# Two coupled recurrences: a set of scales for the first 32 steps and another for the rest, and a second layer that ends by halves

## The diff under test

The loads are put in another order: layer 0's weights, the first 32 steps of x in pieces of 8, layer 1's weights, the rest of x. The scales of steps 0 to 31 come from x of those steps alone. The second set, from all of x, is found in slots 2 to 11, beside the recurrences, and the recurrent weights are multiplied by the ratio of the two scales into a second copy (`w_later`), which lies over the raw input weights. Layer 1's input weights are squared, rounded and cut in the first slots, on ScalarE and VectorE instead of GpSimd. The bias is loaded as columns, split by VectorE, turned by TensorE and copied out by ScalarE before ScalarE's first squares; the three-row copies on GpSimd go. From step 120 on, layer 1 goes by halves like layer 0, in layer 0's PSUM banks.

```diff
-TURN1, SPREAD1, TAKE1, ROUND1 = 0, 1, 2, 3
-GROUPS = FIRST, IN1, REC1 = range(3)
-GROUP_SIZE = (3, 1, 1)
+EPOCH, EPOCH_TURN = 32, 10
+SQUARES_REC1, TURN_IN1, TURN_REC1, ROUND_IN1, ROUND_REC1 = 0, 0, 2, 2, 5
+PEAKS = (2, 2, 1, 1, 1, 1, 1, 1, 1, 1)
+RESCALE = (12, 16)
+SECOND_FROM = 5
+GROUPS = FIRST, REC0, IN1, REC1 = range(4)
+GROUP_SIZE, SQUARE_PARTS = (2, 1, 1, 1), (2, 2, 2, 4)
...
-    X_ENDS = [*range(0, T, 16), T - 8, T]
+    PEAK = 8
+    X_ENDS = [*range(0, EPOCH, PEAK), *range(EPOCH, T + 1, 2 * PEAK)]
+    ALONE = T - LAG
+    def pieces(layer, step):
+        return HALVES if layer == 0 or step >= ALONE else (range(K),)
...
@@ sync @@
             load_w(0, W_IN, wz)
             load_w(0, W_REC, wh0)
-            load_w(1, W_IN, wx)
             for n, (begin, end) in enumerate(zip(X_ENDS, X_ENDS[1:])):
+                if begin == EPOCH:
+                    load_w(1, W_IN, wx)
+                    load_w(1, W_REC, wh1)
                 sp.dma_start(x_in[:, begin:end], x[:, begin:end]).then_inc(x_loaded[n], DMA_INC)
-            load_w(1, W_REC, wh1)
...
@@ tensor @@
-            for group in (FIRST, IN1):
-                turn_squares(group)
-                spread_early(group)
-            pe.wait_ge(x_peak_part_made, len(X_ENDS) - 4)
-            keep_warm(WARM)
-            turn_x_peak()
+            for layer in range(2):
+                turn_bias(layer)
+            pe.wait_ge(b_made, 2)
+            turn_squares(FIRST)
+            spread_early(FIRST)
             keep_warm(2)
-            spread_set(0)
+            turn_squares(REC0)
+            keep_warm(4)
+            turn_x_peak(0)
             keep_warm(3)
-            pe.wait_ge(b_step[0], 8)
+            spread_set(0, 0)
+            keep_warm(3)
...
+                    if u >= ALONE:
+                        product_by_halves(1, u)
+                    else:
+                        ...
@@ scalar @@
+            for layer in range(2):
+                act.wait_ge(b_turned, layer + 1)
+                nc.scalar.activation(b_stat[layer][:, :], b_turned_rows[layer], ACT.Copy).then_inc(b_made, 1)
+            for n in range(SQUARE_PARTS[FIRST]):
+                sum_weight_squares(FIRST, 0, W_IN, n)
             act.wait_ge(cond_loaded, DMA_INC)
-            ...
+            for n in range(SQUARE_PARTS[FIRST]):
+                sum_squares(FIRST, COND, n, h_init[:, of(HALVES[n])])
+            sum_weight_squares(REC0, 0, W_REC, 0)
             act.wait_ge(early_made[FIRST], 1)
+            round_w(0, W_IN, 0, early[FIRST][:, W_IN:W_IN + 1], W_PARTS)
+            sum_weight_squares(REC0, 0, W_REC, 1)
+            round_w(0, W_IN, 1, early[FIRST][:, W_IN:W_IN + 1], W_PARTS)
+            sum_weight_squares(IN1, 1, W_IN, 0)
+            load_scales(0, 0)
...
@@ vector @@
+            def rescale_w(layer, n):
+                ...
+                nc.vector.tensor_scalar(w_part(w_later[layer][n // 2], n % 2), w_part((w_hi, w_lo)[n // 2][layer][W_REC], n % 2),
+                                        ratio[layer][:, :], None, ALU.mult).then_inc(w_later_made[layer], 1)
...
-            for n in range(2, len(X_ENDS) - 1):
-                if n < 2 + W_PARTS:
-                    cut_w(0, W_IN, n - 2, early[FIRST][:, W_IN:W_IN + 1], W_PARTS)
-                find_x_peak_part(n)
-            find_x_cap()
-            find_scales(0)
...
+            first_state(0)
+            sum_parts_of_squares(REC0)
+            cut_w(0, W_IN, 0, early[FIRST][:, W_IN:W_IN + 1], W_PARTS)
+            find_caps(REC0)
+            add_state_cap(0)
+            for n in range(EPOCH // PEAK):
+                find_x_peak_part(n)
+                if n == 1:
+                    cut_w(0, W_IN, 1, early[FIRST][:, W_IN:W_IN + 1], W_PARTS)
+            find_x_peak(0)
+            find_x_cap(0)
+            find_scales(0, 0)
...
+                for n in peaks_of(at):
+                    find_x_peak_part(n)
+                if at == EPOCH_TURN - 1:
+                    find_x_peak(1)
+                if at == EPOCH_TURN:
+                    find_x_cap(1)
+                    for layer in range(2):
+                        find_scales(layer, 1)
...
+                for layer in range(2):
+                    if 0 <= at - RESCALE[layer] < 4:
+                        rescale_w(layer, at - RESCALE[layer])
```

More of the change, by code:

```diff
@@ L55, in cond_recurrences @@
     HALVES = (range(K // 2), range(K // 2, K))
-    PIECES = (HALVES, (range(K),))
-    X_ENDS = [*range(0, T, 16), T - 8, T]
+    PEAK = 8
[3 more added lines that the diff above has]
+        return HALVES if layer == 0 or step >= ALONE else (range(K),)
     def nth(layer, step, piece=None):
-        pieces = len(PIECES[layer])
-        return (step + 1) * pieces if piece is None else step * pieces + piece + 1
+        earlier = 2 * step if layer == 0 else step + max(0, step - ALONE)
+        return earlier + (len(pieces(layer, step)) if piece is None else piece + 1)
     def nth_state(layer, step, piece=None):
-        return nth(layer, step + 1, piece)
+        if step < 0:
+            return len(pieces(layer, step)) if piece is None else piece + 1
+        return len(pieces(layer, -1)) + nth(layer, step, piece)
     def of(blocks):
@@ L93, in cond_recurrences @@
                               for la in range(2)] for name, dt in (("w", F32), ("w_hi", F16), ("w_lo", F16)))
+        w_later = [[w_raw[la][W_IN][:, :, :].bitcast(F16)[:, :, n * K * P:(n + 1) * K * P] for n in range(2)]
+                   for la in range(2)]
         ident = sb("ident", [P, P])
         ones_row = sb("ones_row", [1, P])
-        ones_wide = sb("ones_wide", [P, P])
-        squares = sb("squares", [P, K * K * P // W_PARTS], BF16)
+        ones_wide = sb("ones_wide", [BIAS_PARTS, P])
@@ L100, in cond_recurrences @@
+        squares = sb("squares", [P, K * K * P // 2], BF16)
         square_parts, square_sum, top, field, caps, early_exp, early_bits, early = (
             [sb(f"{name}{n}", [rows, GROUP_SIZE[n], *more], dt) for n in GROUPS]
-            for name, rows, more, dt in (("square_parts", P, (W_PARTS,), F32), ("square_sum", P, (), F32), ("top", 1, (), F32),
+            for name, rows, more, dt in (("square_parts", P, (4,), F32), ("square_sum", P, (), F32), ("top", 1, (), F32),
                                          ("field", 1, (), I32), ("caps", 1, (), F32), ("early_exp", 1, (), I32),
@@ L104, in cond_recurrences @@
                                          ("early_bits", 1, (), I32), ("early", P, (), F32)))
[L105 to L109, removed]
+        x_peak_parts = sb("x_peak_parts", [P, T // PEAK])
+        x_peak, x_top, x_field, x_cap = ([sb(f"{name}{e}", shape, dt) for e in range(2)] for name, shape, dt in (
+            ("x_peak", [P, 1], F32), ("x_top", [1, 2], F32), ("x_field", [1, 2], I32), ("x_cap", [1, 2], F32)))
@@ L120, in cond_recurrences @@
-        b_rest = per_layer(sb, "b_rest", [P, K * P])
-        b_stat = per_layer(sb, "b_stat", [P, K * P], BF16)
-        scale_row = per_layer(sb, "scale_row", [P, P], BF16)
+        cap_sums = per_layer(sb, "cap_sums", [1, 2])
+        sums, set_exp, set_bits, scales, scale_row = (
+            [[sb(f"{name}{la}{e}", shape, dt) for e in range(2)] for la in range(2)] for name, shape, dt in (
+                ("sums", [1, 2], F32), ("set_exp", [1, 4], I32), ("set_bits", [1, 4], I32), ("scales", [P, 4], F32),
+                ("scale_row", [BIAS_PARTS, P], BF16)))
@@ L133, in cond_recurrences @@
         table_out = sb("table_out", [P, 1])
-        acc0 = [[bank(f"acc0_{half}{par}")[:, :].rearrange("p (n g t b) -> p n g t b", n=2, g=2, b=B)
-                 for par in range(2)] for half in range(2)]
+        acc0_bank = [[bank(f"acc0_{half}{par}") for par in range(2)] for half in range(2)]
+        acc0 = [[a[:, :].rearrange("p (n g t b) -> p n g t b", n=2, g=2, b=B) for a in banks] for banks in acc0_bank]
         acc1_bank = [bank(f"acc1_{par}") for par in range(2)]
@@ L210, in nth_piece, with epoch_of, squares_before, peaks_of @@
             return n + 1 - (0 if layer else 2 * CHUNK[0] // PIECE)
+        def epoch_of(step):
+            return int(step >= EPOCH)
+        def squares_before(group):
+            return sum(GROUP_SIZE[n] * SQUARE_PARTS[n] for n in range(group))
+        def peaks_of(at):
+            first = EPOCH // PEAK + sum(PEAKS[:at])
+            return range(first, first + PEAKS[at]) if at < len(PEAKS) else ()
         block = ctx.enter_context(nc.Block())
@@ L284, in where, with w_rec @@
                 return divmod(step, CHUNK[layer]) if step else (1, 0)
+            def w_rec(layer, step, n):
+                return w_later[layer][n] if epoch_of(step) else (w_hi, w_lo)[n][layer][W_REC]
             def product_lo(layer, step, gs, ks):
@@ L290, in product_lo @@
                     for k in ks:
-                        mm = nc.tensor.matmul(acc[:, 0, at, :], w_lo[layer][W_REC][:, k, g * P:(g + 1) * P],
```

(155 more changed lines are left out.)

291 lines of the change are left out of this document (149 added, 142 removed).

## The computation

```python
def _L0_cond_ref(h_t, z, W, b, alpha):
    Wh = W[:, :D]; Wz = W[:, D:]
    leak = 1.0 - alpha
    def step(h, z_t):
        gate = jax.nn.sigmoid(h @ Wh.T + z_t @ Wz.T + b)
        h_new = jnp.tanh(h * leak + gate * z_t)
        return (h_new, h_new)
    ...
def _L1_cond_ref(x, h0, Wx, Wh, b):
    xw = jnp.einsum('ntd,dh->nth', x, Wx) + b
    def step(prev_h, xw_t):
        next_h = jnp.tanh(xw_t + prev_h @ Wh)
        return (next_h, next_h)
    ...
x = x + _L0_cond_ref(cond_1024, x, L0_cond_W, L0_cond_b, L0_cond_alpha)
x = x + _L1_cond_ref(x, cond_1024, L1_cond_Wx, L1_cond_Wh, L1_cond_b)
```

## The kernel as it stood

| | before |
|---|---|
| time, median of 3 runs | 373.4 us (373.2 to 373.58) |
| time of the profiled execution | 375.98 us |
| span of its slowest core | 374.0 us |
| PE busy | 323.5 us (87%) |
| DVE busy | 255.7 us (68%) |
| ACT busy | 248.2 us (66%) |
| POOL busy | 134.4 us (36%) |
| DMA, share of 16 engines, 0 to 30 us | 0.77, 1.00, 0.97 in each 10 us |

### Profiler output for the unedited kernel

One profiled execution on the slowest core, in us unless ns is written; L12 is line 12 of the kernel. 1 busy time (PEld: TensorE's weight loads), 2 busy tenths in 40 slices (PEclk: granted clock), 3 DMA queues, 4 the chain that ended last, 5 costly groups with the idle time before them and its releaser, 6 DMA issues.

```text
span 373.6 us, 23120 instructions; the slowest of 8 cores (367.9 to 374.0 us)
## 1 busy us (share of the span) xinstructions
PE 323.5 (87%) x9947; PEld 310.5 (83%) x9947; DVE 255.7 (68%) x1231; ACT 248.2 (66%) x1178; POOL 134.4 (36%) x350
## 2 busy tenths in 40 slices
PE   0105657899999999999999999999999999999873
PEld 0002545799999999999999999999999999999873
DVE  0297657777777777777777777777777777666521
ACT  4652525577777777777777777777777777776621
POOL 3532027333333333333333333333333333333210
PEclk9999665699999999999999999999999999996665
DMA  7993000000000000000000000000000000000000
GB/s 155 294 329 126 1 2 3 4 5 31 6 31 8 27 10 27 9 25 14 25 12 24 15 21 18 12 23 11 28 10 29 9 29 6 33 4 31 5 32 28
DMA packets 5298, 14.10 MB, mean 38 GB/s; under 512 B 838, under 2 KB 1094, under 8 KB 5196
## 3 DMA queue, kind: packets, MB, share of 16 engines
q1 hardware_dynamic: 4896, 12.59, 10.8%
q10 hardware_dynamic: 300, 0.05, 0.1%
HBM read 8.44 MB, written 4.19 MB: 34 GB/s over the span
## 4 chain that ended last, share of the span: by engine, by line
PE 80%; DVE 9%; DMA 4%; ACT 3%; issue 2%; SPq 1%; ACTq 0%; POOLq 0%; POOL 0%; DVEq 0%
PE acc L301 27%; PE acc L291 26%; PE acc L274 16%; PE acc L276 8%; DMA x_in<-x 4%; PE acc L271 3%; DVE x_peak_parts L545 2%; ACT h L469 1%; DVE z L627 1%; PE gate L237 1%; DVE arg L640 1%; SPq L218 1%; DVE h_parts L648 1%; DVE w_lo_rec L588 1%; DVE w_lo_in L588 1%
## 5 line engine op out<-in xcount | busy, mean ns | idle before, releaser
L291 PE MATMUL acc<-h_parts,w_lo_rec 128*128 128x16 f16 x4096 | 160.2, 170 | 10.0 <-ACT h_parts L474 5.3
L301 PE MATMUL acc<-h_parts,w_hi_rec 128*128 128x32 f16 x4096 | 155.9, 178 | 0.3
L627 DVE TENSOR_REDUCE z<-acc 128x64 f32<-128x128 f32 (+1 forms) x381 | 93.3, 246 | 83.3 <-PE acc L301 62.4
L291 PEld LDWEIGHTS acc<-h_parts,w_lo_rec 128*128 128x128 f16 x4096 | 136.0, 97 | 14.4 <-ACT h_parts L474 7.3
L301 PEld LDWEIGHTS acc<-h_parts,w_hi_rec 128*128 128x128 f16 x4096 | 130.2, 97 | 0.8 <-DVE h_parts L648 0.2
L274 PE MATMUL acc<-x_parts,w_hi_in 128*128 128x128 f16 (+1 forms) x768 | 124.0, 248 | 0.0
L276 PE MATMUL acc<-x_parts,w_lo_in 128*128 128x64 f16 (+1 forms) x768 | 113.6, 210 | 0.0
L758 POOL TENSOR_TENSOR x_leaked<-h,leak 128x64 f32<-128x64 f32 x127 | 43.5, 343 | 180.6 <-DVE h_parts L648 180.5
L274 PEld LDWEIGHTS acc<-x_parts,w_hi_in 128*128 128x128 f16 x768 | 73.6, 102 | 3.0
L276 PEld LDWEIGHTS acc<-x_parts,w_lo_in 128*128 128x128 f16 x768 | 73.5, 102 | 0.0
L463 ACT ACTIVATE gate<-z 128x32 f32<-128x32 f32 x256 | 51.0, 201 | 33.5 <-DVE z L627 14.4
(11 more groups left out here) (89 smaller groups left out, 164.7 us busy)
## 6 DMA issues: line engine op xcount, KB each, us to landing
out<-outs SPq DMA_DIRECT2D x15, 256.0 KB, 2.2
x_in<-x SPq DMA_DIRECT2D x7, 512.0 KB, 15.7
w_rec<-wh SPq DMA_DIRECT2D x4, 512.0 KB, 15.2
w_in<-wz SPq DMA_DIRECT2D x2, 512.0 KB, 6.1
w_in<-wx SPq DMA_DIRECT2D x2, 512.0 KB, 12.2
x_in<-x SPq DMA_DIRECT2D x2, 256.0 KB, 19.5
out<-outs SPq DMA_DIRECT2D x1, 192.0 KB, 1.9
b_rows<-b ACTq DMA_DIRECT2D x6, 2.0 KB
```

What stands on the lines that cost most here:

```text
L291: mm = nc.tensor.matmul(acc[:, 0, at, :], w_lo[layer][W_REC][:, k, g * P:(g + 1) * P], h_parts[layer][:, k, 0, :], start=first and step == ...
L301: mm = nc.tensor.matmul(acc[:, :, at, :], w_hi[layer][W_REC][:, k, g * P:(g + 1) * P], h_parts[layer][:, k, :, :], start=False, stop=k == ...
L627: nc.vector.tensor_reduce(z[layer][:, of(ks), :], acc(chunk), AXIS.X, ALU.add).then_inc(z_made[layer], 1)
```

## On the chip

Change in run time: +12.7%.

The changed kernel takes 421.28 us (median; 418.89 to 421.85) against 373.3 us before, a ratio of 1.1274 with a 95% interval of 1.1228 to 1.132: 13% slower, where 367.5 us was forecast.

The account below looks back on a forecast made before the run. Where the change acts first, the prediction took set-up as the bound: step 0 waits for scales from all of x. Its sum was 373.4 - 7 + 3 - 1.7 = 367.7 us; it predicted 367.5 us, range 362 to 372.

Parts of the forecast that it names:

- the head: Set-up before step 0: x no longer sets the start, step 0 starts near 36.5 us, 7 us gained.
- the first steps: Steps after the start, taking on VectorE's added work: much fits into waits for TensorE, 3 us charged.
- the tail: Layer 1 alone at the end, by halves: 1.65 us instead of 2.00 us for some five of eight steps, 1.7 us gained.
- the bias chain: In the set-up: bias load ends last, ScalarE takes the bias out of PSUM before its first squares, at about 12 us.
- From there to the last maximum of x: Set-up after the bias: 8 us of squares and rounding on ScalarE, some 6 us on VectorE, maximum known at about 26.5 us.
- from the maximum to the first recurrent product: End of the set-up, without the warming products: 9.85 us, as in the kernel before.
- VectorE's new work: In the first steps: twelve maxima over eight steps, layer 1 input weights, second scales, eight rescalings; about 16 us in all.
- The reason given: For layer 1 alone at the end: one half's sum, tanh and rounding overlap the other half's products.
- The way to the slower side that the prediction named: Set-up and first steps: later bias, gain only 3 us; VectorE passes on 7 us; 376 us; chance of slower 0.07.

## Review

### Why the prediction was wrong

**Main cause of the loss: the bias product was cut to 3 rows.** The prediction added up the head, the first steps and the tail, and took the steady steps as unchanged. They went from 2.34 to 2.63 us each. The change gives the weights of the matmul that adds the bias 3 rows where they had 128, three of them filled in both; what a product over 3 rows costs among products over 128 was a term that the prediction put at nothing, without a reason. The matmul itself takes 198 instead of 189 ns, but the weight loads around it no longer overlap: its load starts only when the one before it has ended, and the next one starts 0.15 us after it, instead of 0.03 us. The kernel before with only this edit, its bias products over 3 rows, took 413.25 us against 374.8 us, 0.20 us for each of 192 products; the changed kernel with the bias on 128 rows took 385.26 us instead of 421.28 us. With 65 rows the kernel before took 374.71 us, no change. The page TensorEngine Tiling (Array Packing) of the Trainium skill says under Key Properties that "Changing tiling mode (not just tile) drains the TensorE", and lists modes of 32, 64 and 128 rows under Available Configurations; by that 3 rows are another mode than their neighbours' and 65 rows are not, if the mode goes by the number of rows. The traces agree: 0.20 us a product with 3 rows, none with 65. That the mode changes and the array drains is the page's account; no run here shows either, and the runs show the broken overlap and its price. Row counts between 3 and 65 were not measured.

**The head, forecast 7 us, brought nothing.** The prediction said that the largest |x| would no longer set the start and that the bias would end last; both were right. The step that failed is the time of the bias chain, put at about 12 us in all. Already in the kernel before the bias's load was waited for until 12.5 us. In the changed kernel it landed at 15.1 us, its split, turn and copy took it to 18.9 us, and only then did ScalarE begin its squares. From there to the last maximum of x it was 14.1 us, as forecast (14 us); from the maximum to the first recurrent product 11.1 us, forecast 9.85 us (9.8 us with the bias on 128 rows). The product came at 44.12 us instead of 36.5 us (43.39 us before). With the bias on 128 rows and moved behind the squares, the squares started at 5.9 us, the first recurrent product at 32.0 us, and the time fell from 1.028 to 1.0061 of the kernel before, about 8 us. The saving was in the change and was hidden by the order of its own set-up.

**The first steps were to give back 3 us and gave back 12.** Steps 0 to 20 took 68.2 us with the bias on 128 rows, 55.7 us before. VectorE's new work was put at about 16 us, and VectorE was busy for 14.0 us more in these steps (its maxima go over ten slots, not eight); the term that was mis-sized is how much of it fits into waits. VectorE goes in order, so a maximum of 0.6 us or the search for the scales stands ahead of the next step's sum, and through it ahead of TensorE: the step from slot 10 to 11, with the search for both layers' scales, took 6.05 us instead of 2.34 us. TensorE's granted clock was also lower for longer: from 60 to 80 us TensorE was busy for 13.6 us instead of 17.8 us, and from 80 to 100 us it was granted 0.71, where it had been 1.00 before. With the second set of scales left out, on top of the 128 rows, the kernel took 375.5 us against 373.9 us before: about 9 us belong to the second set. How much of these is work and how much the lower clock was not separated.

**The tail, forecast 1.7 us, came as forecast.** The prediction said that layer 1, alone at the end, would take 1.65 us a step by halves instead of 2.00 us, in some five of eight steps. With 128 rows it took 1.63 to 1.74 us in six of the eight. Against the same kernel with layer 1 in one piece to the end, the last eight steps took 14.7 us instead of 16.6 us, and the stretch behind the last sum 0.2 us more: 1.7 us. The whole times, 385.26 and 386.27 us, have ratios whose intervals overlap, so they don't show it by themselves. The reason given was right in part: the first half's sum runs beside the other half's products, but the products start only behind both tanh.

By the ratios, 37 us of the loss come from the 3 rows and 10.5 us (1.028) are left with 128 rows. The profiled executions of that kernel and of the kernel before, 383.5 and 374.0 us on their slowest cores, differ by 9.5 us: 2.3 us less in the head, 12.4 us more in steps 0 to 20, 0.9 us more from there to the last eight steps, 1.8 us less in these and 0.2 us more behind them (each rounded). The way to the slower side that the prediction named, a later bias and costlier steps with a head gain of 3 us and a charge of 7 us, at 376 us, did happen: without the 3 rows it was 2.3 us and 12.4 us, a loss of 10 us. The larger cause was not among the terms. Even with 128 rows, no kernel tried here was faster than the one before: the nearest stood at 1.0036 and 1.0061 of it.

### What to carry to other kernels

When operand shapes change in a diff, look at every product in the steady loop for the number of rows it contracts over. A small product among full ones is safe with as many rows as they have, filled with zeros; here 65 rows were free too, 3 were not, and nothing between was tried. Its price is seen in the distance between weight loads, not in its own duration. When a maximum or a scale is taken off the head, find what becomes the last arrival there, look up in the old trace when its load lands, and put small late loads behind the work that doesn't need them. Work moved from the head into the first steps of an in-order engine is not free because the engine's busy share has room; it is charged wherever it stands ahead of the step's own chain. When a step is cut into halves, measure it between like halves: from the first half of one step to the second half of the next it was 2.05 us, from first half to first half 1.73 us.

### What the runs showed of the hardware that was not expected

A matmul over 3 rows between matmuls over 128 rows cost 0.20 us. The profile gives PE as busy for 100.00 us of 100 with it and 99.97 us without it, at the full granted clock, and yet 2,948 matmuls were done instead of 3,307: a PE that shows as busy had lost 11% of its rate. The same matmul over 65 rows cost nothing (ratio 0.9997).

Two loads of 2 KB each for the bias, as 16 bytes for each of 128 partitions and issued at 1.7 us, were waited for until 15.1 us (13.5 us in another run), while the DMA engines moved 154 GB/s in the first 10 us and 289 GB/s in the next. As six single rows of 2 KB, issued from 2.8 us on, the bias had been waited for until 12.5 us in the kernel before, beside 188 and 323 GB/s. What of the difference is the form of the load and what its order was not separated.
